# Tiles of 127 gathered edges instead of 128 in a four-layer graph network

## The diff under test

The constant of 128 is split in two: `LANES` (128) for node chunks and buffers, and `P` (127) for the edges of a tile. There are 424 groups of 508 edges, so 1,696 indirect DMAs per layer, each of 127 rows. Index loads have 127 rows too. The attribute load of 127 rows becomes two, of 112 and of 15 rows, each with a semaphore of its own, and VectorE waits for both. The 8 added groups are put before the first woven chunk. Matmuls on edges work on 127 rows or columns; what works on nodes stays at 128.

```diff
-P = 128
+LANES = 128
+P = 127
 D = 96
 J = 4
 GE = P * J
-CB = P * J
+CB = LANES * J
+EVEN = 112
@@ SyncE
-                sp.dma_start(idx[:, q, :], a["src_cols"][:, bass.ds(g.value(J), J)]).then_inc(idx_loaded[q], 16)
+                sp.dma_start(idx[0:P, q, :], a["src_cols"][:, bass.ds(g.value(J), J)]).then_inc(idx_loaded[q], 16)
...
-                    sp.dma_start(attr[:, q, 0:J * D], a["attr96"][bass.ds(g.value(P), P), :]
+                    sp.dma_start(attr[0:EVEN, q, 0:J * D], a["attr96"][bass.ds(g.value(P), EVEN), :]
                                  ).then_inc(attr_loaded[q], 16)
+                    sp.dma_start(attr[EVEN:P, q, 0:J * D], a["attr96"][bass.ds(g.value(P, EVEN), P - EVEN), :]
+                                 ).then_inc(attr_rest_loaded[q], 16)
@@ GpSimd
                     pool.indirect_dma_start(
-                        out=gat[:, to, j * D:(j + 1) * D], out_offset=None, in_=table,
-                        in_offset=bass.IndirectOffsetOnAxis(ap=idx[:, indices, j:j + 1], axis=0),
+                        out=gat[0:P, to, j * D:(j + 1) * D], out_offset=None, in_=table,
+                        in_offset=bass.IndirectOffsetOnAxis(ap=idx[0:P, indices, j:j + 1], axis=0),
                     ).then_inc(done, 16)
@@ TensorE
-                    mm = pe.matmul(ps[b][0:D, 0:WIN], lhs[:, j * D:(j + 1) * D],
-                                   hot[:, g.slot(4), j * WIN:(j + 1) * WIN], start=(j == 0), stop=(j == J - 1))
+                    mm = pe.matmul(ps[b][0:D, 0:WIN], lhs[0:P, j * D:(j + 1) * D],
+                                   hot[0:P, g.slot(4), j * WIN:(j + 1) * WIN], start=(j == 0), stop=(j == J - 1))
@@ VectorE
                                 dve.wait_ge(attr_loaded[q], slot_value(s, n_attr[l], 16))
-                                dve.tensor_tensor(msg[:, b, :], gat[:, q, :], attr[:, q, 0:J * D],
+                                dve.wait_ge(attr_rest_loaded[q], slot_value(s, n_attr[l] - 1, 16))
+                                dve.tensor_tensor(msg[0:P, b, :], gat[0:P, q, :], attr[0:P, q, 0:J * D],
                                                   ALU.mult).then_inc(msg_ready, 1)
```

More of the change, by code:

```diff
@@ L38 @@
 STAGES = 6
+LAP_GROUPS = 16
 PRIME = 2
+EVEN = 112
 _BLOCKS = [("Wpre", D), ("Wm2", D), ("We", D), ("Wm1a", D), ("Wm1b", D), ("W1_0", D), ("W1_1", D),
@@ L88, in steps, with laps @@
         yield Step(s)
-def laps(eng, n_chunks, lap, lag):
+def laps(eng, n_chunks, lap, lag, before):
     first = first_step(lap)
@@ L101, in laps @@
         yield Step(s), None, None
-    with eng.Fori(0, 2 * lap // SLOTS) as i:
+    with eng.Fori(0, before // SLOTS) as i:
         for s in range(SLOTS):
@@ L106, in laps @@
         for s in range(lap):
-            yield Step(lag + 2 * lap + s, i, lap), *chunk(s, Step(0, i, 1))
+            yield Step(lag + before + s, i, lap), *chunk(s, Step(0, i, 1))
     for s in range(lap + lag):
-        yield Step(n_chunks * lap + lag + s), *chunk(s, Step(n_chunks - 2))
+        yield Step(before + (n_chunks - 2) * lap + lag + s), *chunk(s, Step(n_chunks - 2))
 def first_step(lap):
@@ L126, in build @@
     NP = NCH * CB
-    LAP = G // (NCH + 1)
-    BEFORE = 2 * LAP + first_step(LAP) + 1
-    assert CA * NCH == N and LAP * (NCH + 1) == G and LAP % (2 * SLOTS) == 0
+    LAP = LAP_GROUPS
+    PRE = G - (NCH - 1) * LAP
+    BEFORE = PRE + first_step(LAP) + 1
+    assert CA * NCH == N and LAP % (2 * SLOTS) == 0 and PRE % SLOTS == 0 and PRE >= 2 * LAP and G % 4 == 0 and G <= 4 * LANES
     GP = G // 4
@@ L148, in build @@
         aggT = sb("aggT", [D, NP + WIN])
[L149 to L152, removed]
+        gat = sb("gat", [LANES, SLOTS, J * D])
+        attr = sb("attr", [LANES, SLOTS, CB])
+        idx = sb("idx", [LANES, SLOTS, J], I32)
+        drow = sb("drow", [LANES, ROWSLOTS, CB], I32)
         bwin = sb("bwin", [WIN, ROWSLOTS, D])
[L154 to L160, removed]
+        raw = sb("raw", [LANES, 2, J * D])
+        msg = sb("msg", [LANES, 2, J * D])
+        hot = sb("hot", [LANES, 4, J * WIN])
+        hotT = sb("hotT", [WIN, 2, CB])
+        hid = sb("hid", [D + 1, 2, CB])
+        rel = sb("rel", [LANES, G * J])
+        first_bc = sb("first_bc", [LANES, G])
         first_i = sb("first_i", [1, G + 1], I32)
@@ L163, in build @@
         buf_b = sb("buf_b", [D, 2, CB])
[L164 to L168, removed]
+        nrm = sb("nrm", [LANES, 2, J * D])
+        iota = sb("iota", [LANES, CB])
+        part = sb("part", [LANES, 1])
+        chunk0 = sb("chunk0", [LANES, NCH])
+        ident = sb("ident", [LANES, LANES])
         bn = sb("bn", [D, NCH * 6])
         bnv = sb("bnv", [D, 8])
[L171 to L180, removed]
+        st = sb("st", [LANES, 2, J * 6])
+        mv = sb("mv", [LANES, 2, J * 2])
+        vare = sb("vare", [LANES, 2, J])
+        rstd = sb("rstd", [LANES, 2, J])
+        neg_half = sb("neg_half", [LANES, J])
+        eps_row = sb("eps_row", [LANES, J])
+        lo = sb("lo", [LANES, 4])
+        hi = sb("hi", [LANES, 4])
+        span = sb("span", [LANES, 4])
+        off = sb("off", [LANES, J])
         table_in = sb("table_in", [D, 1])
[L182 to L185, removed]
+        root = sb("root", [LANES, J])
+        guess = sb("guess", [LANES, J])
+        better = sb("better", [LANES, J])
+        w = sb("w", [LANES, WCOLS])
         def wt(name, rows=D):
@@ L189, in wt @@
             return w[0:rows, at:at + width]
-        dst_rows_tmp = attr[0:GP, 0:4, :].bitcast(I32)
+        dst_rows_tmp = attr[0:GP, 0:4, 0:GE].bitcast(I32)
         tabs = drow[:, :, :].rearrange("p s e -> p (s e)").bitcast(F32)[:, 0:4 * J * D]
         tabs = tabs.rearrange("p (b e) -> p b e", b=2)
-        dst_cols_tmp = drow[:, :, :].rearrange("p s e -> p (s e)")[:, 0:G * J]
+        dst_cols_tmp = drow[0:P, :, :].rearrange("p s e -> p (s e)")[:, 0:G * J]
         hot_wide = drow[:, :, :].rearrange("p s e -> p (s e)").bitcast(F32)
@@ L206, in build @@
         MM1, MM2, TR, BACK = [4, 4, 4, 6], [5, 5, 5, 7], [0, 6, 0, 6], [2, 7, 2, None]
-        ps = [ctx.enter_context(nc.psum_tensor(f"ps{i}", [P, 512], F32)) for i in range(8)]
+        ps = [ctx.enter_context(nc.psum_tensor(f"ps{i}", [LANES, 512], F32)) for i in range(8)]
         weights_loaded = sem("weights_loaded")
@@ L222, in build @@
         attr_loaded = [sem(f"attr_loaded{q}") for q in range(SLOTS)]
+        attr_rest_loaded = [sem(f"attr_rest_loaded{q}") for q in range(SLOTS)]
         gathered = [sem(f"gathered{q}") for q in range(SLOTS)]
@@ L351, in _ @@
             half = WCOLS // 2
-            sp.dma_start(w[:, 0:half], a["weights"][:, 0:half]).then_inc(stored[0], 16)
-            sp.dma_start(w[:, half:WCOLS], a["weights"][:, half:WCOLS]).then_inc(stored[1], 16)
+            sp.dma_start(w[0:EVEN, 0:half], a["weights"][0:EVEN, 0:half]).then_inc(stored[0], 16)
+            sp.dma_start(w[0:EVEN, half:WCOLS], a["weights"][0:EVEN, half:WCOLS]).then_inc(stored[1], 16)
             sp.wait_ge(bounds_found, 2)
@@ L404, in _ @@
                     sp_lag = SLOTS + 3
-                    for g, c, stage in laps(sp, NCH, LAP, sp_lag):
+                    for g, c, stage in laps(sp, NCH, LAP, sp_lag, PRE):
                         early = l == 0 and g.i is None and g.const < SLOTS
@@ L473, in _ @@
             pool.wait_ge(pool_consts, 8)
-            pool.affine_select(out=ident[:, :], in_=ident[:, :], pattern=[[-1, P]],
+            pool.affine_select(out=ident[:, :], in_=ident[:, :], pattern=[[-1, LANES]],
                                compare_op=ALU.not_equal, fill=1.0, base=0,
@@ L540, in window_sums, with edge_product @@
                 for j in range(J):
-                    mm = pe.matmul(ps[b][0:D, 0:WIN], lhs[:, j * D:(j + 1) * D],
-                                   hot[:, g.slot(4), j * WIN:(j + 1) * WIN], start=(j == 0), stop=(j == J - 1))
+                    mm = pe.matmul(ps[b][0:D, 0:WIN], lhs[0:P, j * D:(j + 1) * D],
+                                   hot[0:P, g.slot(4), j * WIN:(j + 1) * WIN], start=(j == 0), stop=(j == J - 1))
                 mm.then_inc(seg_done, 1)
-            def edge_product(lhs, bank, weights):
+            def edge_product(lhs, bank, weights, rows=P):
                 for j in range(J):
-                    mm = pe.matmul(ps[bank][:, j * D:(j + 1) * D], lhs[:, j * P:(j + 1) * P], weights,
+                    mm = pe.matmul(ps[bank][0:rows, j * D:(j + 1) * D], lhs[:, j * rows:(j + 1) * rows], weights,
                                    start=True, stop=True)
@@ L594, in _ @@
                 with pe.If(general == 0):
-                    for s, c, stage in laps(pe, NCH, LAP, lag):
+                    for s, c, stage in laps(pe, NCH, LAP, lag, PRE):
                         if l == 0 and s.within(G):
@@ L604, in _ @@
                             pe.wait_ge(hotT_ready, g.value(1, 1))
-                            pe.matmul(ps[4 + b][0:D, :], bwin[:, rs, :], hotT[:, b, :], start=True, stop=False)
```

(46 more changed lines are left out.)

32 lines of the change are left out of this document (16 added, 16 removed).

## What the kernel has to compute

```python
x = _layernorm(x + _L0(x, ...))   # msg = relu(x[src] + edge_attr_32 @ We + be)
x = _layernorm(x + _L1(x, ...))   # h = gelu(x @ Wpre + bpre); msg = h[src] * edge_attr_96
x = _layernorm(x + _L2(x, ...))   # msg = x[src]
x = _layernorm(x + _L3(x, ...))   # e = relu([x[src], x[dst]] @ Wm1 + bm1) @ Wm2 + bm2
                                  # msg = e * edge_attr_96
# in every layer:
aggr = segment_sum(msg, dst)      # then two matmuls with activation over the nodes
# layers 0 and 2: batch norm over all nodes before the residual
```

## The kernel as it stood

| What | Value |
|---|---|
| Time, median of three | 8758.88 us |
| Span of the profiled execution | 8790.9 us |
| TensorE matmul (PE) busy | 5327.6 us, 61% |
| VectorE (DVE) busy | 2234.4 us, 25% |
| ScalarE (ACT) busy | 872.3 us, 10% |
| GpSimd (POOL) busy | 6459.8 us, 73% |
| The chain that ended last | POOL 63%, issue 23%, PE 10% |
| Queue of GpSimd's gathers, share of 16 DMA engines | 15.9% |
| Queue of SyncE's loads and stores, share of 16 DMA engines | 12.4% |

### Its profile

How to read it: one execution, slowest core, us unless ns; L and a number is a source line. 1 busy time by engine, 2 the same in 40 slices (tenths; PEclk the granted TensorE clock), 3 DMA queues, 4 the chain that set the end, 5 groups by cost and what they waited for, 6 DMA issues and landing times.

```text
span 8790.9 us, 107091 instructions
## 1 busy us (share of the span) xinstructions
PE 5327.6 (61%) x25678; PEld 4228.1 (48%) x25678; DVE 2234.4 (25%) x6695; ACT 872.3 (10%) x1434; POOL 6459.8 (73%) x6773
## 2 busy tenths in 40 slices
PE   6777777777333333333333333333359999999999
PEld 5666666666322222222222222222247777676776
DVE  2222222223222222222211111111142323323323
ACT  1111111112100000000000000000031111111111
POOL 7777777775677777777677777777757777767766
PEclk9999999999999999999999999999996858857867
DMA  3222222221333333333211111111124434434433
GB/s 85 55 54 55 55 55 54 55 55 48 80 78 83 80 81 79 80 79 80 65 40 40 40 40 40 40 40 40 40 80 106 114 93 111 114 92 114 112 95 97
DMA packets 680841, 624.50 MB, mean 71 GB/s; under 512 B 408744, under 2 KB 531369, under 8 KB 680585
## 3 DMA queue, kind: packets, MB, share of 16 engines
q0 software_dynamic: 212992, 327.58, 15.9%
q1 hardware_dynamic: 467793, 296.27, 12.4%
HBM read 598.60 MB, written 24.58 MB: 71 GB/s over the span
## 4 chain that ended last, share of the span: by engine, by line
POOL 63%; issue 23%; PE 10%; DVE 1%; DMA 1%; POOLq 0%; ACT 0%; SPq 0%; DVEq 0%; ACTq 0%
POOL gat L481 63%; PE ps L607 3%; PE ps L605 3%; PE ps L548 2%; PE ps L541 2%; DVE nrm L887 0%; PE ps L664 0%; DVE st L867 0%; DMA aggT<-in_xT 0%; POOLq L489 0%; PE ps L573 0%; DMA gat<-tab_a,idx 0%; POOLq L504 0%; PE ps L566 0%; DMA idx<-in_src_cols 0%
## 5 line engine op out<-in xcount | busy, mean ns | idle before, releaser
L541 PE MATMUL ps<-hot,msg 128*96 128x64 f32 x9984 | 1699.3, 344 | 1547.9 <-DVE msg L983 1094.2
L541 PEld LDWEIGHTS ps<-hot,msg 128*96 128x96 f32 x9984 | 1541.9, 252 | 1702.0 <-issue 1150.6
L481 POOL DMA_INDIRECT gat<-tab_a,idx x1664 | 1608.8, 967 | 595.8 <-issue 493.9
L481 POOL DMA_INDIRECT gat<-tab_h,idx x1664 | 1611.6, 969 | 517.1 <-issue 506.8
L481 POOL DMA_INDIRECT gat<-in_x,idx x1664 | 1598.5, 961 | 517.1 <-issue 505.6
L481 POOL DMA_INDIRECT gat<-tab_x,idx x1664 | 1576.0, 947 | 527.0 <-issue 506.8
L541 PE MATMUL ps<-hot,gat 128*96 128x64 f32 x3328 | 637.2, 373 | 1328.8 <-DMA gat<-tab_x,idx 1328.8
L541 PEld LDWEIGHTS ps<-hot,gat 128*96 128x96 f32 x3328 | 567.7, 275 | 1427.1 <-issue 1325.9
L859 DVE TENSOR_TENSOR aggT<-aggT,ps 96x64 f32 x1664 | 362.1, 218 | 2329.2 <-PE ps L541 2059.9
L548 PE MATMUL ps<-w,attr 33*128 33x96 f32 x3328 | 840.0, 431 | 29.6 <-issue 29.6
L548 PEld LDWEIGHTS ps<-w,attr 33*128 33x128 f32 x3328 | 740.1, 325 | 111.8 <-issue 66.0
(11 more groups left out here) (89 smaller groups left out, 2206.8 us busy)
## 6 DMA issues: line engine op xcount, KB each, us to landing
attr<-in_attr SPq DMA_DIRECT2D x832, 192.0 KB
drow<-in_dst_rows SPq DMA_DIRECT2D x416, 128.0 KB
idx<-in_src_cols SPq DMA_DIRECT2D x1664, 2.0 KB
gat<-in_x,idx POOLq DMA_INDIRECT x1664
attr<-in_attr0T SPq DMA_DIRECT2D x416, 64.0 KB
gat<-tab_h,idx POOLq DMA_INDIRECT x1664
gat<-tab_x,idx POOLq DMA_INDIRECT x1664
gat<-tab_a,idx POOLq DMA_INDIRECT x1664
```

The source lines that it names most:

```text
L481: pool.indirect_dma_start(out=gat[:, to, j * D:(j + 1) * D], out_offset=None, in_=table, in_offset=bass.IndirectOffsetOnAxis(ap=idx[:, ind ...
L541: mm = pe.matmul(ps[b][0:D, 0:WIN], lhs[:, j * D:(j + 1) * D], hot[:, g.slot(4), j * WIN:(j + 1) * WIN], start=(j == 0), stop=(j == J - 1))
```

## On the chip

New time over old: 2.255, so slower.

The changed kernel takes 19,774.21 us (median of three, 19,773.84 to 19,779.44) against 8,758.88 us before: 2.255 times as long, with a 95% interval of 2.237 to 2.274. The profiled execution's span is 19,771.8 us.

What follows compares the result with a forecast made beforehand. The prediction took GpSimd's gathers to bound layers 0 to 2 and TensorE to bound layer 3. It summed 8,759 - 453 + 25 = 8,330 us, with a range of 7,800 to 8,960 us.

Steps and rivals of the forecast that it cites:

- GpSimd sets the pace in layers 0 to 2: Layers 0 to 2: GpSimd's gathers, 944 ns in the median and starting every 1.25 to 1.27 us, set the pace.
- the 453 us that the sum takes off for a shorter gather instruction in layers 0 to 2: GpSimd's gather instruction, layers 0 to 2: the forecast's sum subtracts 453 us.
- The cost of the 32 added gathers per layer, 121 us in layers 0 to 2: Layers 0 to 2: 1.9% more gathers at an unchanged instruction add 121 us to 6,306 us.
- Layer 3 bound by TensorE, with 25 us more: Layer 3: TensorE, 96% busy, sets the pace; added groups, partly paid back by narrower matmuls, cost an estimated 25 us.
- One DMA engine can bear 127 rows, in about 3.4 us: Gather DMA: 127 rows on one engine need about 3.4 us, hidden if successive gathers go to different engines.
- The index rows on one engine would end no wait: Index loads: their rows, all on one DMA engine, are small and should not end a wait.
- The range, which ended at 8,960 us: Whole kernel: 7,800 to 8,960 us; chances 0.53 faster by over 2%, 0.26 within 2%, 0.21 slower by over 2%.

## Afterwards

### Why the prediction was wrong

**The main cause.** The forecast of 8,330 us rested on a cheaper gather instruction, and it became dearer. A gather of 127 rows takes GpSimd 2,548 ns instead of 944 ns, and GpSimd issues 6,784 gathers one after the other, at a pace that everything else keeps up with. The kernel before with nothing changed but the gathers behind its first eight groups, at 127 rows, took 19,254.91 us against 8,814.81 us. The changed kernel with its gathers alone put back at 128 rows took 9,094.09 us, so 10,680 of its 19,774.21 us hang on that one row. 6,784 x 1,604 ns are 10,882 us; in layer 3 some 170 us of it fall into time in which GpSimd had waited.

**GpSimd sets the pace in layers 0 to 2: right.** It did so before, at 1.25 to 1.27 us from gather to gather, and does so at 2.85 to 2.88 us now.

**The failed step: the 453 us that the sum takes off for a shorter gather instruction in layers 0 to 2.** No row and no run shows that term; it was the author's assumption. What the runs showed in its place has the other sign: the instruction grew by 1.60 us, from 944 to 2,548 ns, and those layers by 2,746 to 2,768 us each. The instruction's time did not go with the number of rows (122 took 1,661 ns, 127 took 2,539 ns, 128 took 944 ns) but with the length of the lists. The traces' packets show the lists. A gather of 128 rows has 16 packets of 8 rows each. A gather of 127 rows has its rows in 12 packets and beside them 180 packets of 4 B pieces, which add up to 15 lists of 127. With lists of 8, 31, 61 and 127 (120, 124, 122 and 127 rows in all) the instruction took 978, 1,292, 1,661 and 2,539 ns. With 127 rows of 96 B instead of 384 B it took 2,539 ns again, so it is not the moving of the rows that holds it up. That it is these filling entries that take the time fits all of this, but no run could take them away from a list of 127, so it is inferred from the packets and the line.

At each of the eight counts below 128 the packets with rows split into as many lists as the largest number up to 16 that divides the count: 1 with 127, 2 with 122, 4 with 124, 5 with 125, 14 with 126, 15 with 120, 16 with 112 and with 64. The fewer the lists of rows, the longer the instruction took (2,539, 1,661, 1,292, 1,199, 981, 978, 925 and 900 ns). Each gather has 16 packets of 4 B of its own, also where one engine has all rows.

**The cost of the 32 added gathers per layer, 121 us in layers 0 to 2: right in size when seen alone.** In the changed kernel with its gathers put back at 128 rows those layers grew by 112 us from first to last gather.

**Layer 3 bound by TensorE, with 25 us more: wrong for the changed kernel.** A gather every 2.86 us is slower than anything TensorE has to do there, so its busy share fell from 96% to 61% and the layer grew from 2,194 to 4,855 us. TensorE was not alone at the limit before either: the chain of waits through that layer lay on the gathers for 43% and on TensorE's four costliest lines for 36%, so a busy share of 96% was read as more than it says. With gathers of 64 rows and the same matmuls the layer took 2,038 us instead of 2,194 us, TensorE being busy for 96% again, at a granted clock of 0.80 instead of 0.73; what is cause there and what effect stays open. The 25 us were also too small by themselves. They were an estimate, lowered from 1.9% of the layer for narrower matmuls, and no run shows such a saving: in the stretches of layer 3 (6,800 to 8,600 us before, 7,000 to 8,900 us in the changed kernel with 128 rows per gather, granted clock 0.73 in both) the matmul of gathered rows and `ident` took 344 ns in the mean with 128 columns and 344 ns with 127, the one on the 64 table rows 803 ns with 512 and 816 ns with 508. With 128 rows per gather the layer was 111 us longer, with waits of VectorE on a load of 64 table rows (276 us in 129 times) that were not among the longest before. SyncE's queue has one more load per group and 19% of the chain there. Whether that load alone does it was not tried.

**One DMA engine can bear 127 rows, in about 3.4 us: right in size, but not put to the test.** The packets with rows took 2.76 us per gather, and a gather landed 6.8 us after its issue in the median, which 8 slots hide. With 2.85 us from gather to gather one engine could keep up even alone. At the 1.25 us of the kernel before, several engines would have had to take turns (2.76 / 1.25 = 2.2), and that was never needed. That successive gathers do not all use the same engine is seen in the changed kernel: in at least 756 of 6,783 cases a packet with rows of the next gather started over 20 ns before the last one of this gather had ended. That this step held is in part luck.

**The index rows on one engine would end no wait: wrong at the start.** The load of destination columns ahead of them has 127 rows too. Its 127 packets of 6,784 B went one behind the other until 52.41 us, the first index packet started at 52.42 us, and the first gather began at 54.6 us instead of 11.1 us. In the kernel before, the packets of that load overlapped and were done at 9.21 us. The change costs 44 us there, small beside the cause above. The prediction weighed the index rows and not what stood ahead of them.

**The range, which ended at 8,960 us: too narrow to the slower side.** The instruction is what changed, by 1,604 ns. It is not an odd number of rows that makes it long: 125 rows took 1,199 ns and the even 124 took 1,292 ns. The range ended where it did because the unknown term was bounded by a guess, although it stood in every one of some 5,000 instructions that set the pace of three layers.

### What to carry to other kernels

Give a gather issued by GpSimd a row count that is a multiple of 16 (64, 112 and 128 rows took 900 to 944 ns here); where that can't be, take one with a large divisor up to 16 (120 or 126 cost 35 ns more than 128 here, 127 cost 1,600). When a change alters how an instruction is prepared, and that instruction is on the path thousands of times, one row with one shape gives no slope: measure a second shape before trusting a sign. Look also for direct loads with the same number of rows: here a large one on one DMA engine held back the small ones behind it for some 44 us.

### What the runs showed that was not expected

A gather that uses fewer than 16 engines comes with packets of 4 B pieces, as if for the others: 1,905 pieces per gather at 127 rows, 7,620 B of it. The packets' share of the engines' time rose with it from 3.36 to 9.09 us of engine time per gather (15.9% x 16 x 8,790.9 us / 6,656 and 19.5% x 16 x 19,771.8 us / 6,784). With rows of 96 B it was 19.8 us: the pieces then came 43 to a packet instead of 11, and such a packet of 172 B took 452 ns in the median, where one of 44 B took 25 ns. Why is open. That gather moved a quarter of the row bytes and kept the DMA engines busy for twice as long.

TensorE's granted clock was at the lower of the two levels that the trace has (0.50 and 1.00 of full speed) in layers 1 and 2 of the changed kernel's profiled execution, where the engine was busy for 16%. It fell at 5,044 us, at the end of a stretch of 115 us between the gathers of layers 0 and 1 in which TensorE was busy for 77%, and rose for the first time at 14,803 us, between the gathers of layers 2 and 3. The kernel before with only its gathers at 127 rows was busy for 77% in the like stretch between layers 0 and 1 and kept 1.00 through layers 1 and 2, busy for 16% as well; its layer 2:

```profile
10000.00:14000.00 4000.00, 626.42 (x2896) 492.66 (x2896) 212.59 (x726) 29.61 (x44) 3571.60 (x1406) 1.00 0.21 20
```

The matmuls on gathered rows took 374 ns in the mean at the lower clock and 373 ns in the kernel before, so the layer's records (their ends are modelled) don't show a cost, and the time shows none: the changed kernel's three executions had a mean granted clock of 0.636, 0.635 and 0.884 and took 19,773.84, 19,774.21 and 19,779.44 us. In layer 2 both kernels space their gathers by the instruction and its 0.30 us (2.853 us and 2.847 us from first to last over their number less one), 6 ns apart, where the instructions are 9 ns apart. Since one and the same kernel had a mean of 0.635 and of 0.884, the clock's fall is not tied to what the two kernels differ in alone. What decides it stays open.
